# ScalarE in place of VectorE for the normalising step of one layer norm, with an offset from GpSimd

### Which function is being tuned?

```python
x = x + att * g @ Wo.T
xn2 = _ln(x, ln2_w, ln2_b)          # (x - mean) / sqrt(var + 1e-5) * w + b
sx2 = _token_shift(xn2, state[:, i0])
xk = xn2 + sx2 * ffn_maa_k
xr = xn2 + sx2 * ffn_maa_r
rr = jax.nn.sigmoid(xr @ ffn_Wr.T)
kk = jnp.square(jax.nn.relu(xk @ ffn_Wk.T))
x = x + rr * (kk @ ffn_Wv.T)
```

### What does the change do?

For the norms `f2` and `f3`, VectorE stops after the moments. GpSimd makes one more column, `offset = -mean * rstd`, and ScalarE computes `x * rstd + offset` for the four tiles ahead of its evacuations. TensorE waits for ScalarE's tiles. The fillers ahead of the four tiles go from 6, 6, 6, 3 to 8, 4, 4, 4. `offset` takes 32 bytes a partition.

```diff
+    offset, at = place('offset', [P, C], at)
...
-                if tc > 0:
+                if tc > 0 and tag[0] != 'f':
                     dve_normalise(dve, tag, tc - 1, out)
                     if after is not None:
                         after(tc - 1)
...
                 nc.gpsimd.tensor_tensor(rstd[:, tc:tc + 1], varep[:, tc:tc + 1], minus_half[:, 0:1], ALU.pow)\
                     .then_inc(*pool_done.reach('rstd', tag, tc))
+                if tag[0] == 'f':
+                    pool.wait_ge(*pool_done.when('rstd', tag, tc))
+                    nc.gpsimd.tensor_scalar(offset[:, tc:tc + 1], moments[:, tc, 0:1], rstd[:, tc:tc + 1], -1.0,
+                                            ALU.mult, ALU.mult).then_inc(*pool_done.reach('offset', tag, tc))
+
+        def act_normalise(act, tag, out):
+            for tc in range(C):
+                act.wait_ge(*pool_done.when('offset', tag, tc))
+                nc.scalar.activation(out[:, tc, :], x[:, tc, :], ACT.Identity, bias=offset[:, tc:tc + 1],
+                                     scale=rstd[:, tc:tc + 1]).then_inc(*act_done.reach('xn', tag, tc))
...
-            FILL |= {f'a{l}': (0, 0, 7, 3), f'f{l}': (6, 6, 6, 3)}
+            FILL |= {f'a{l}': (0, 0, 7, 3), f'f{l}': (8, 4, 4, 4)}
...
                     fill(pe, tile, FILL[tag][t], t)
-                    pe.wait_ge(*dve_done.when('xn', tag, t))
+                    pe.wait_ge(*(act_done if tag[0] == 'f' else dve_done).when('xn', tag, t))
...
             high_part('gated', C - 1, 2, dve_done.when('gated', l, C - 1))
+            act_normalise(act, f'f{l}', xn2)
             for c in range(C + 2):
                 if c < C:
                     act_norm(act, f'f{l}', xa, f'ln2_w_{l}', f'ln2_b_{l}', shift=1, chunks=(c,))
```

### What does the profiler show before the change?

How to read it: one execution, slowest core, us unless ns; L and a number is a source line. 1 busy time by engine, 2 the same in 40 slices (tenths; PEclk the granted TensorE clock), 3 DMA queues, 4 the chain that set the end, 5 groups by cost and what they waited for, 6 DMA issues and landing times. The chain is left out here.

```text
span 4118.8 us, 68676 instructions
## 1 busy us (share of the span) xinstructions
PE 3784.9 (92%) x25656; PEld 2347.6 (57%) x25656; DVE 2621.2 (64%) x5691; ACT 2143.6 (52%) x4272; POOL 1648.2 (40%) x1849
## 2 busy tenths in 40 slices
PE   7889899999999889999998988999999889899999
PEld 4555574656655457564655545756565554565656
DVE  4765736766676574676767656467666675646766
ACT  5755743433675574343466657334347575733434
POOL 3554443232455444322245545422325644442232
PEclk9999999999999999999999999999999999999999
DMA  4032220202303222020320412211022132211102
GB/s 139 16 98 69 82 82 22 82 11 80 109 16 101 68 81 82 22 82 11 113 77 15 126 52 82 72 42 61 22 107 76 41 95 67 77 67 36 62 31 104
DMA packets 94538, 275.98 MB, mean 67 GB/s; under 512 B 25472, under 2 KB 25984, under 8 KB 73088
## 3 DMA queue, kind: packets, MB, share of 16 engines
q1 hardware_dynamic: 94208, 271.58, 20.4%
HBM read 201.24 MB, written 4.19 MB: 50 GB/s over the span
## 5 line engine op out<-in xcount | busy, mean ns | idle before, releaser
L838 POOL TENSOR_SCALAR probs<-probs,row_inv 128x512 f32<-128x512 f32 x1024 | 693.0, 693 | 637.8 <-DVE row_inv L753 637.7
L697 ACT ACTIVATE probs<-probs,row_max 128x512 f32<-128x512 f32 x1024 | 733.5, 725 | 129.0 <-DVE row_max L769 127.1
L592 PE MATMUL ps<-ident,probs 128*128 128x128 f32 x4096 | 598.5, 286 | 178.2 <-ACT pT L691 151.0
L592 PEld LDWEIGHTS ps<-ident,probs 128*128 128x128 f32 x4096 | 468.4, 144 | 388.4 <-ACT pT L691 216.6
L691 ACT ACTIVATE pT<-ps 128x512 f32<-128x512 f32 x768 | 429.0, 601 | 105.7 <-PE ps L592 105.3
L377 PE MATMUL ps<-mix,wring 128*128 128x512 f32 x1024 | 474.1, 599 | 2.5 <-DMA wring<-in_blocks_dram 2.5
L567 PE MATMUL ps<-kstack,qstack 96*128 96x512 f32 (+1 forms) x1024 | 374.4, 460 | 11.3 <-DVE row_max L769 7.5
L769 DVE CUSTOM_DVE_ANT_0 probs<-ps,maskA 128x512 f32<-128x512 f32 x512 | 329.2, 681 | 43.4 <-PE ps L567 43.4
L769 DVE CUSTOM_DVE_ANT_0 probs<-ps,neg 128x512 f32<-128x512 f32 x512 | 340.7, 685 | 8.9
L377 PEld LDWEIGHTS ps<-mix,wring 128*128 128x128 f32 x1024 | 192.4, 191 | 199.5 <-issue 180.8
L1572 POOL TENSOR_TENSOR hinv<-hvar,minus_half 128x32 f32<-128x32 f32 x24 | 146.2, 6093 | 374.0 <-DVE hvar L1292 374.0
(11 more groups left out here) (180 smaller groups left out, 7158.7 us busy)
## 6 DMA issues: line engine op xcount, KB each, us to landing
wring<-in_blocks_dram SPq DMA_DIRECT2D x151, 1024.0 KB, 5.1
qstack<-hi SPq DMA_DIRECT2D x256, 64.0 KB, 2.0
kstack<-hi SPq DMA_DIRECT2D x256, 64.0 KB, 2.0
maskA<-in_mask_dram SPq DMA_DIRECT2D x9, 1024.0 KB, 7.9
rows<-in_rows_dram SPq DMA_DIRECT2D x8, 1024.0 KB, 6.4
qstack<-hi SPq DMA_DIRECT2D x256, 32.0 KB, 2.0
qstack<-lo SPq DMA_DIRECT2D x128, 64.0 KB, 2.0
kstack<-lo SPq DMA_DIRECT2D x128, 64.0 KB, 2.0
```

What stands on the lines that cost most here:

```text
L592: ins = nc.tensor.transpose(tile[:, qc * P:(qc + 1) * P], probs[:, m % PSLOTS, qc, kc * P:(kc + 1) * P], ident[:, :])
L697: nc.scalar.activation(p, p, ACT.Exp, bias=row_max[:, n % PSLOTS, qc:qc + 1], scale=-1.0, accum_out=row_sum[:, n % PSLOTS, qc:qc + 1]).the ...
L838: nc.gpsimd.tensor_scalar(p, p, row_inv[:, (n - 1) % PSLOTS, qc:qc + 1], 1.0, ALU.mult, ALU.mult)\
```

### How long did it take before?

| | |
|---|---|
| median of 3 runs | 4126.38 us (4117.89 to 4131.3) |
| the profiled execution, time / span | 4120.6 us / 4118.8 us |
| TensorE matmul busy | 3784.9 us (92%) |
| VectorE busy | 2621.2 us (64%) |
| ScalarE busy | 2143.6 us (52%) |
| GpSimd busy | 1648.2 us (40%) |
| mean granted clock of TensorE | 0.986 |

### Faster or slower?

Change in run time: -0.36%.

| | before | after |
|---|---|---|
| median of 7 runs | 4125.55 us | 4106.04 us (4095.92 to 4113.35) |
| ratio | | 0.9964, 95% interval 0.9948 to 0.998 |
| the profiled execution, time / span | 4120.6 / 4118.8 us | 4110.28 / 4108.5 us |
| mean granted clock of TensorE there | 0.986 | 0.984 |

The account below looks back on a forecast made before the run. The norm stage was taken as bound by a chain through VectorE and GpSimd to the transposes: 0.86 us less, 0.48 and 0.15 more, about 0.2 us won, eight times 1.6 us; forecast 4125 us, range 4117 to 4132.

Parts of the forecast that it names:

- a chain through VectorE, GpSimd, the normalised tile and the transposes: Norm between output projection and feed-forward, eight places: statistics, root, normalised tile and last transposes were claimed to bound the stage.
- the chain behind starts earlier by the same 0.2 us: After each of eight norms: ScalarE's first evacuation and the mixing start 0.2 us earlier, 1.6 us of 4126 in all.
- whether they end before their tiles: TensorE's fillers in the norm: eight take 2.0 us ahead of the first tile, four 1.0 us ahead of each other.
- 0.86 us less: VectorE in each norm: two normalisings of 0.43 us leave, so the last tile's moments come 0.86 us earlier.
- 0.48 and 0.15 more: Last tile: 0.48 us for GpSimd's extra instruction with hand-over; 0.15 us for normalising in 0.70 on ScalarE, 0.55 on VectorE.
- the 0.70 of the evacuations: ScalarE's normalising in the norm, put at about 0.70 us because three evacuations of the same size take 2.11 us.
- The way to slower: Offset takes 0.7 us or more on GpSimd, which paces all four tiles: 4134 us; slower by over 0.3%, chance 0.04.

### Why was the prediction wrong?

**The main cause.** The kernel became 15 us faster (ratio 0.9964, 0.9948 to 0.998) where 1.6 us, no measurable change, were forecast. 3.8 us are the shorter norm stage. The rest comes from the number of the fillers, and not from what they do in the norm: the new counts add up to 20 where the old ones were 21, and the eight fillers that are gone shift all of TensorE's later instructions against the places where the next block of instructions has to be loaded. In bursts of 128 small matmuls TensorE outran that load and stood still for about 2 us, in the kernel before near the end of a burst in layer 3 of samples 2 and 4 among others. In the changed kernel those places lie behind the bursts, where the load costs less or nothing. Such standstills add up to 18.6 us in the mean of five traces with 21 fillers and to 14.0 us in that of five with 20. The changed kernel with one filler more per norm, the norm stage as short as before, lost 11 us of the 20 us that it gained on one chip (0.9979 against 0.9952). With the new filler counts alone put into the kernel before, the stage as long as ever, it took 8 us less (0.998, 0.9964 to 0.9997). That the count of the fillers made the rest is shown by these runs; the standstills account for 4.6 us of it, and what makes up the remainder isn't shown.

**Where the change acts.** The prediction read the norm stage as a chain through VectorE, GpSimd, the normalised tile and the transposes, and asked only what that chain gives. That was the chain that set the stage's length, though its sum came out at 0.48 us and not 0.2. The step that failed is the one that carried it to the end: "the chain behind starts earlier by the same 0.2 us, and eight times that is 1.6 us". It took the rest of the kernel as untouched, and the profile before had the evidence that it isn't: 206 packets of instructions with 3.38 MB, 16 KB each, on its page, and 13.6 us of "issue" ahead of the weight loads of the bursts that read the state, among the waits of the weight loads:

```profile
PEld ps L1018 <- issue: 13.6, 20, 2.7
```

TensorE runs one long stream of instructions, and whatever adds or takes one moves all behind it against the places of the loads: one gap stands ahead of the 9390th weight load in the traces with 21, 20 and 19 fillers per norm alike.

**The fillers.** The prediction asked whether they end before their tiles. Ahead of the last tile they do: eight matmuls take 1.06 us from 4061.49, and the transposes wait until 4062.84. Ahead of the first they end 0.07 us behind it (16 matmuls from 4056.35 to 4058.30, the tile at 4058.23), which isn't waited for at the end. It didn't count them. Their sum was the part that mattered.

**The terms of the sum.** The forecast was 0.86 us less, 0.48 and 0.15 more, so 0.2 us won. Measured was 0.91 less and 0.43 more, 0.48 us won per norm, 3.8 us in eight. Two terms were mis-sized against each other, and a third was left out. The one left out is on GpSimd. Its first instruction fell from 0.39 to 0.19 us and its hand-over from 0.48 to 0.27; before, in these eight norms it took 0.39 whenever VectorE's normalising ran at the same time (4069.62 inside 4069.45 to 4069.97) and 0.19 where it didn't, so taking that instruction off VectorE freed GpSimd too. The two mis-sized ones nearly cancel. The way from the root's start to the normalising grew from 0.58 to 0.96 us (0.38, forecast 0.48), and the normalising itself with its hand-over from 0.60 to 0.86 (0.26, forecast 0.15), since the one on ScalarE took 0.81 us and not the 0.70 of the evacuations.

The Trainium skill, page "SBUF — State Buffer", section "Who interferes with whom", says that VectorE's `tensor_scalar` can take the port pair that it shares with GpSimd, and that the other engine then waits for the whole instruction. The trace agrees in kind: 0.39 us beside VectorE's `tensor_scalar`, 0.19 us without it. That the port is the reason was not tested by itself.

**The way to slower.** Feared was an offset of 0.7 us on GpSimd that sets the pace. It took 0.27 us, GpSimd was idle for 0.32 us ahead of each of the last three tiles, and the pace stayed VectorE's, 1.52 us from add to add.

**The rivals that fell.** That the extra tile shifts the addresses of others: alone it gave 1.0014 (0.9995 to 1.0033), no gain. That the new counts keep TensorE's clock up in the norm: the granted clock is 1.00 there with both. That it was the luck of executions: the changed kernel gave 0.9964, 0.9962 and 0.9952 on three occasions.

**What stays open.** Where a load meets a burst could be told ahead; whether a gap then comes couldn't always, and the time isn't settled to the microsecond. Between 21 and 20 fillers lie 11 and 12 us where ScalarE normalises, on two chips, and where VectorE does, 8 us on one chip and 4 us (with an interval that has zero in it) on another. The move with 21 fillers gave 0.999, 1.0007 and 0.9979 on three chips, a spread wider than the stage's 3.8 us. The standstills for loads differ by 4.6 us between the two counts, which with the stage's 3.8 us makes 8.4 us, at the lower edge of the 8 to 21 us measured. The clock drops behind the gaps may be the remainder: one gap and its drop cost 3.6 us together, but another gap of 2.1 us had none. The ten traces don't show it, since their granted clocks lie at 0.984 to 0.986 with 21 fillers and at 0.981 to 0.987 with 20. Over all runs on the chip with 19, 20 and 21 fillers the mean granted clock was 0.9847, 0.9852 and 0.9840, the lowest with 21. Instructions added at another place, with the norms left alone, weren't tried.

### What carries over to other kernels?

Where an engine issues hundreds of short instructions in a row, read its waits for "issue" by line, and count what a change adds to or takes from that engine's stream, even far ahead of the burst: here one tiny filler per norm, 0.25 us of work off the critical path, was worth 4 to 12 us of 4120. When such a gap appears, look for an instruction packet 2 to 3 us ahead of its end, and compare its place over traces with different counts; if it keeps its number in the engine's stream while the burst around it moves, it is a load of instructions and neither data nor semaphores. Take the waits of weight loads and of matmuls one by one, as their sum counts a standstill twice. And time a change of this kind with its count alone beside it, or the gain is put down to the wrong part.

### What did the runs show of the hardware?

TensorE can outrun the load of its instructions. The page shows 206 packets in the instruction queue that loads while TensorE works, 3.38 MB, so 16 KB each; the pairs of a burst went by at 13 ns each (1.64 us for 126). Six to eleven loads of a trace with 20 or 21 fillers left a gap, of 1.4 to 3.2 us, inside a burst or among the first matmuls behind it, and it ended 2.1 to 2.9 us after the packet's start. At the other loads of the traces before and after, the longest such wait is 0.8 us.

```profile
q8 instruction: 206, 3.38, 0.3%
```

The Trainium skill, page "Runtime: NRT & Kernel Launch", section "Instruction fetch mechanics", says that instructions come in blocks of 16 KiB, each of 256 instructions, that the engine fetches the next block itself while it works, and that this is mostly hidden, as the sequencer dispatches slower than the blocks fill. The 16 KB packets agree, and so does "mostly": six to eleven of 206 loads show. In and just behind these bursts it isn't hidden: there the measurement decides, and it is up to 3.2 us of standstill at a block.

The clock can fall behind such a gap: after 1.83 us without work the granted clock was 0.73 and 0.78 in the two windows behind it, where the kernel without the gap has 1.00. After 2.10 us in another burst of the same trace it stayed at 1.00.
